# Moving GpSimd's normalisation of the next batch one pair step later in a fused attention and feed-forward kernel

### What is the reference?

```python
xn = _layernorm(x, ln1_w, ln1_b)
latn = _layernorm(latents, ln2_w, ln2_b)
q = latn @ Wq
kv_input = jnp.concatenate([xn, latn], axis=1)
kv = kv_input @ Wkv
k, v = jnp.split(kv, 2, axis=-1)
...
q, k, v = (heads(q), heads(k), heads(v))
scale = 1.0 / np.sqrt(np.sqrt(DIM_HEAD))
weight = jnp.einsum('bhld,bhnd->bhln', q * scale, k * scale)
weight = jax.nn.softmax(weight.astype(jnp.float32), axis=-1).astype(weight.dtype)
out = jnp.einsum('bhln,bhnd->bhld', weight, v)
out = out.transpose(0, 2, 1, 3).reshape(b, l, INNER)
return out @ Wo
...
x = x + _L0_xattn_ref(ctx_1024, _layernorm(x, axis=-1), ...)
```

### Which lines change?

In GpSimd's queue, `centre` of the next batch is issued in pair step 2 in place of 1, and `scale` in pair step 3 in place of 2. Both come behind the `low_o` of their step, as before. This holds for each batch but the last, so for batches 1 to 7; batch 0 is normalised elsewhere. The instructions, their number and their operands are the same.

```diff
                         elif not first:
                             low_o(b - 1, PAIRS + r - 2)
                         if last < 2:
-                            if r == 1:
+                            if r == 2:
                                 centre(b + 1)
-                            if r == 2:
+                            if r == 3:
                                 scale(b + 1)
```

### Where does the old version spend its time?

How to read it: one execution, slowest core, us unless ns; L and a number is a source line. 1 busy time by engine, 2 the same in 40 slices (tenths; PEclk the granted TensorE clock), 3 DMA queues, 4 the chain that set the end, 5 groups by cost and what they waited for, 6 DMA issues and landing times. The chain is left out here.

```text
span 1636.4 us, 28264 instructions
## 1 busy us (share of the span) xinstructions
PE 1466.3 (90%) x9884; PEld 1202.7 (73%) x9884; DVE 947.5 (58%) x1786; ACT 881.6 (54%) x2200; POOL 571.8 (35%) x640
## 2 busy tenths in 40 slices
PE   4999999999999999869999995799998529999995
PEld 4878787878787878657889883556565528888885
DVE  5776767666767676565211116487778554444442
ACT  3886868677878787545111113466565214445442
POOL 6514141414141410144000015323231026787875
PEclk9999999999999999959999997799999659999998
DMA  4300000000000000014489963000000323445542
GB/s 137 125 1 21 1 20 2 21 3 20 2 20 1 1 2 1 1 53 133 156 314 320 315 229 52 26 8 13 10 1 1 117 67 106 128 118 124 122 122 27
DMA packets 74430, 120.25 MB, mean 73 GB/s; under 512 B 6992, under 2 KB 55120, under 8 KB 74288
## 3 DMA queue, kind: packets, MB, share of 16 engines
q1 hardware_dynamic: 63584, 101.76, 19.2%
q0 software_dynamic: 10704, 16.65, 5.1%
HBM read 99.78 MB, written 18.61 MB: 72 GB/s over the span
## 5 line engine op out<-in xcount | busy, mean ns | idle before, releaser
L483 ACT ACTIVATE a_p<-a_s,a_negmax 128x512 f32<-128x512 f32 x256 | 176.2, 688 | 112.2 <-DVE a_negmax L607 61.7
L607 DVE TENSOR_REDUCE a_negmax<-a_s 128x1 f32<-128x512 f32 x256 | 176.3, 689 | 77.4 <-PE a_s L346 73.4
L250 POOL TENSOR_TENSOR a_o_l<-a_o,a_o_h 128x256 fp32r<-128x256 f32 x64 | 47.1, 736 | 392.3 <-ACT a_o_h L508 392.3
L1490 ACT ACTIVATE h_probs<-h_scores,h_negmax 128x256 f32<-128x256 f32 x256 | 118.0, 474 | 83.5 <-DVE h_negmax L1657 83.5
L355 PEld LDWEIGHTS a_t<-ident,a_p 128*128 128x128 f32 x1024 | 122.2, 141 | 51.6 <-issue 22.6
L355 PE MATMUL a_t<-ident,a_p 128*128 128x128 f32 x1024 | 156.9, 276 | 0.6 <-DVE a_pT L622 0.6
L1902 POOL TENSOR_TENSOR n_w_l<-n_raw,n_w_h 128x768 fp32r<-128x768 f32 x64 | 118.4, 1850 | 75.5 <-ACT n_w_h L1945 75.5
L373 PE MATMUL a_out_p<-a_pT,a_v 128*64 128x256 f32 x1024 | 124.6, 385 | 0.0
L345 PE MATMUL a_s<-a_k_hl,a_q_hh 128*128 128x512 f32 x256 | 106.2, 415 | 2.7 <-issue 1.9
L1657 DVE TENSOR_REDUCE h_negmax<-h_scores 128x4 f32<-128x1024 f32 x64 | 78.0, 1220 | 49.9 <-PE h_scores L1584 49.9
L1595 PEld LDWEIGHTS h_turned<-ident,h_probs 128*128 128x128 f32 x512 | 55.2, 142 | 64.4 <-issue 46.3
(11 more groups left out here) (336 smaller groups left out, 4269.7 us busy)
## 6 DMA issues: line engine op xcount, KB each, us to landing
e_w_in<-in_L_ffn_gate_up_proj SPq DMA_DIRECT2D x31, 1024.0 KB, 7.2
n_raw<-in_L_ffn_w SPq DMA_DIRECT2D x64, 384.0 KB, 3.1
e_w_out<-in_L_ffn_down_proj SPq DMA_DIRECT2D x31, 512.0 KB, 5.0
rows_in<-a_zeros SPq DMA_DIRECT2D x1, 3968.0 KB, 15.6
e_rows<-rows_in SPq DMA_DIRECT2D x31, 128.0 KB, 5.0
rows_out<-e_result POOLq DMA_DIRECT2D x31, 128.0 KB, 4.7
a_both<-in_ctx SPq DMA_DIRECT2D x8, 256.0 KB, 2.7
a_both<-in_x SPq DMA_DIRECT2D x8, 256.0 KB, 2.9
```

The source lines that it names most:

```text
L483: act.activation(probs[j][:, :], scores[j % 2][:, :], ACT.Exp, bias=negmax[:, j:j + 1], accum_out=total[:, r % 2, j % 2, j // 2:j // 2 + 1 ...
L607: dve.tensor_reduce(negmax[:, j:j + 1], scores[j % 2][:, :], AX.X, ALU.max, negate=True).then_inc(max_set, 1)
L1490: ins = act.activation(probs[s % 4][:, j, :], scores[s % 2][:, j // 2, j % 2, :], ACT.Exp, bias=negmax[:, s % 4, j:j + 1], accum_out=total ...
```

### How long did it take before?

| | before |
|---|---|
| median of three runs | 1638.14 us (1637.57 to 1642.8) |
| profiled execution, its own time | 1638.14 us |
| span of its profile | 1636.4 us |
| TensorE matmul busy | 1466.3 us, 90% |
| VectorE busy | 947.5 us, 58% |
| ScalarE busy | 881.6 us, 54% |
| GpSimd busy | 571.8 us, 35% |
| granted TensorE clock, mean | 0.946 of full |

### What was predicted before the run?

The prediction took TensorE to bound the attention stage, with GpSimd's normalisation free until TensorE transposes the rows. Seven stalls of 2.4 us, 17 us on 1638.14 us, gave 1655 us, range 1648 to 1659 us.

### What happened to the run time?

The edit cost 1.4% of the run time.

| | before | after |
|---|---|---|
| median | 1639.68 us (4 runs, 1637.57 to 1642.8) | 1662.43 us (4 runs, 1660.37 to 1664.4) |
| profiled execution, its own time | 1638.14 us | 1667.16 us |
| span of its profile | 1636.4 us | 1665.4 us |

The kernel became slower: the ratio is 1.0137, with a 95% interval of 1.0112 to 1.0163, or 22.8 us between the medians.

What follows compares the result with a forecast made beforehand.

Steps and rivals of the forecast that it cites:

- What bounds: Attention stage: TensorE bounds it, busy for 532.92 us of 540 us, against 160.09 us for GpSimd.
- the missing slack: Before pair step 4: scaling ended at 233.61 us, TensorE took the rows at 240.48, so 6.87 us of slack before the change.
- How late the rows come: At TensorE's transposes, end of pair step 4: scaling ends at 242.9 us, 2.4 us late, about 2.5 with the signal.
- What is given back: Step following the stall: VectorE and ScalarE catch up only 0.1 to 0.3 us.
- The other way: Pair steps behind the stall: nearly all 2.4 us given back, time stays at 1639 us; chance 0.06 for within 0.3%.
- the sum: Batches 1 to 7: 7 x 2.4 = 17 us on 1638.14 us, the rest of the kernel untouched.

### Why the prediction had the wait right and the time too small

**What bounds, and the missing slack.** The prediction said that TensorE bounds the attention stage and that GpSimd's normalisation of the next batch is free while it ends before TensorE transposes the rows in pair step 4. This held. Where two of three steps of the root were left out, so that GpSimd needed 2.2 us less per batch, the same move cost nothing (ratio 1.0001).

**How late the rows come.** The prediction worked out a lateness of about 2.5 us from the durations of the kernel before: the centring starts behind the subtraction of step 2, one more subtraction comes between, and the scaling follows. The trace after has TensorE idle for 2.41 us there, and for 2.36 us on average over the 7 batches. The transposes start 3.07 us behind the ones before them, where they had started 0.49 us behind, so 2.58 us of lateness. This step held.

**What is given back.** The prediction put it at 0.1 to 0.3 us per batch. In a batch whose clock stayed full the period grew by 2.32 us, so 0.26 us came back. The other way, that nearly all is given back in the steps behind, did not happen: TensorE had hardly any idle time to give back, 7 us in 540 us of the stage before.

**The step that failed: the sum.** It was 7 x 2.4 = 17 us with every matmul at the rate of before. That priced the wait and put what the wait does to TensorE's clock at nothing, without a reason. The measured difference is 22.8 us (1662.43 against 1639.68 us). (The forecast of 1655 us stood on 1638.14 us for the kernel before, so another 1.5 us of its distance from 1662.43 us is the later median of that kernel.) Behind some waits the granted clock fell from full (2.4 GHz) to half (1.2 GHz) for 3.4 us, in 4 of 7 batches in one profile of the change and in 2 of 7 in another. Such a batch grew by 3.88 us in place of 2.32, so each costs 1.56 us more. The Trainium skill, TensorE: Matmul & The Clock Gate, Terms, puts the penalty at the throttled time times the share of the clock that is withheld. By that, as an estimate, 3.4 us at half clock cost 1.7 us; the 1.56 us measured here agree roughly.

The test for it: with 10 products that nothing reads put into the wait, the rows were just as late, but the granted clock stayed at 1.00 behind all seven waits, and the kernel took 1652.08 us, a ratio of 1.0087 in place of the change's 1.0137 and, in a second measurement, 1.0146. On 1638.14 us a ratio of 1.0087 would be 1652 us, inside the predicted range. The mean granted clock of the whole kernel was 0.946 to 0.950 in the six executions with the wait filled and 0.939 to 0.945 in the eleven of the change. With 5 such products it took 1653.36 us, where the change as it stands took 1661.0 us on the same chip.

**The main cause of the outcome**, then: GpSimd's scaling of the next batch ends 2.6 us after TensorE wants the rows, seven times. In the attention stage the lateness costs 15.5 us (the stage ended at 727.9 us with the rows late and the clock full behind the waits, at 712.4 us with the rows nearly in time), and four stretches at half clock cost another 6.1 us (734.0 us). The kernel before had a stretch of its own in this stage that the change as profiled did not have, near 357 us, behind an idle time of 1.94 us where TensorE goes round its loop. Its stage ended at 713.8 us, so the profiles differ by 20.2 us.

**What stays open.** The medians differ by 22.8 us in one measurement and by 25.0 in the other, the attention stage by 20.2 and 18.5 us in the profiles. So the stage accounts for 3.2 us of the 5.8 us by which the first difference exceeds the predicted 17. The rest lies in later stages, which the change doesn't touch and which vary between executions: from the router's first product to the first transpose of the mixture there are 82.0 to 82.9 us in seven profiles of the study, and 91.0 us in one of the full change. Whether the change has a share in that is not shown. Nor is it shown why half clock follows one wait and not the next: the waits that it followed were 2.03 to 2.42 us long, the others 2.19 to 2.41 us.

### What carries over to other kernels?

Work on an idle engine is free up to a deadline, so work out for each such piece when it ends and when the bounding engine wants it; here 6.9 us of slack became 2.6 us of lateness, as one pair step moved the end of the work by 9.4 to 9.5 us. Where the bounding engine is TensorE, price a new wait above its own length: add the stretches at half rate that may follow it, here 1.56 us each behind a wait of 2.4 us. A range for such a wait needs an upper end at which a stretch follows every one of them.

### What was unexpected of the hardware?

A wait of 2.0 to 2.4 us for the late rows, in TensorE's otherwise full stream, was followed by 3.4 us at 1.2 GHz in 10 of 21 cases over three profiles (4, 4 and 2 of 7), and waits of 1.63 and 1.21 us on average in none of 7 each. Other idle times of the same stage fit in: one of 2.33 us ahead of its last projection was followed by such a stretch in 7 of 8 profiles, and that of TensorE's loop in the four profiles where it lasted 1.87 to 1.95 us and in none of the four where it lasted 1.52 to 1.76 us. Ten or five extra products of 512 columns, whose result nothing reads, kept the clock full behind the waits in the profiles, and with five of them the late kernel was 7.6 us faster than without, on the same chip (1653.36 against 1661.0 us); its trace accounts for 2.3 us of that.
